# A cross-attention perceiver block on eight cores: the first attention with values in column halves, looks by VectorE in pairs, copies by ScalarE, and units and splits in a new order

### Which function is being tuned?

```python
def cross(query, key_value):                    # first attention, 16 heads of 32
    q = (query @ Wq + bq) ; k = (key_value @ Wk + bk) ; v = (key_value @ Wv + bv)
    attn = softmax(clip(einsum('bhqd,bhkd->bhqk', q, k) * D ** -0.5, -1e4, 1e4))
    attn = where(any(isnan(attn)), 1.0 / Nkv, attn)
    return einsum('bhqk,bhkd->bqhd', attn, v).reshape(B, Nq, Cq) @ Wo + bo

x = x + cross(_layernorm(x), ctx_768)
x = x + attn(_layernorm(x), w_qkv, w_out, ...)  # 32 heads of 32 over the 64 latents, then a layernorm
x = x + ffn(_layernorm(x), ...)                 # 512 -> 2048 -> 512, weights rounded to 8 bits by their maximum, low-rank parts
```

### Which lines change?

- The values product is made head by head: each head's 64 probability columns are the weights, its 33 value columns move, and the two heads' outputs go to rows 0 to 63 and 64 to 127 of the bank. The outputs are then taken by one instruction in place of two.
- All looks are VectorE's, seven pairs, after steps 0, 1, 2, 4, 6, 7 and 8; ScalarE has none.
- All copies of turned probabilities are ScalarE's.
- Units 8 to 15 come in another order of kinds, beside steps 2, 3, 4, 6, 7, 8, 9 and 10; step 5 has none.
- Two of the copies of high queries move from VectorE to ScalarE; the second context's split is done by chunks.
- The uniform values use the split weights in fp32r, all after step 11, and are turned by a matmul that adds the parts.
- The warm-up at the start has 24 matmuls in place of 9; the warming beside steps 13 to 15 is left out, and two stand behind the last step.
- x and the query weights are loaded earlier, the output weights later, those of the feed-forward part's second matrix earlier.

```diff
-        UNITS = [(kind, b, u) for b in range(B) for kind in ("keys", "values") for u in range(DC)]
-        BESIDE = {0: [6], 1: [7], **{n: [n + 6] for n in range(2, 10)}}
-        SEEN_BESIDE_BY_ACT = {1: (2,), 2: (3,), 3: (4,), 4: (5,), 6: (8,), 7: (9,), 8: (12,), 9: (13,)}
-        SEEN_BESIDE_BY_DVE = {0: 0, 6: 6, 8: 10}
+        UNITS = [(kind, 0, u) for kind in ("keys", "values") for u in range(DC)]
+        UNITS += [("values", 1, 0), ("keys", 1, 0), ("values", 1, 1), ("values", 1, 2), ("keys", 1, 1), ("values", 1, 3), ("keys", 1, 2), ("keys", 1, 3)]
+        BESIDE = {0: 6, 1: 7, 2: 8, 3: 9, 4: 10, 6: 11, 7: 12, 8: 13, 9: 14, 10: 15}
+        SEEN_AFTER_MAXIMUM = {0: 0}
+        SEEN_AFTER_CLAMP = {2: 4}
+        SEEN_LAST = {1: 2, 4: 6, 6: 8, 7: 10, 8: 12}
...
-            for i in (1, 2):
-                sp.dma_start(wk_raw[:, :, WK_PARTS[i]], a["wk"][:, :, WK_PARTS[i]]).then_inc(wk_loaded[i], DMA)
+            sp.dma_start(wk_raw[:, :, WK_PARTS[1]], a["wk"][:, :, WK_PARTS[1]]).then_inc(wk_loaded[1], DMA)
             sp.dma_start(resid[:], a["x"]).then_inc(x_loaded, DMA)
+            sp.dma_start(wk_raw[:, :, WK_PARTS[2]], a["wk"][:, :, WK_PARTS[2]]).then_inc(wk_loaded[2], DMA)
             sp.dma_start(col_biases[:], a["col_biases"]).then_inc(cols_loaded, DMA)
+            sp.dma_start(wq[:], a["wq"]).then_inc(wq_loaded, DMA)
             sp.dma_start(wv_raw[:], a["wv"]).then_inc(wv_loaded, DMA)
-            sp.dma_start(wq[:], a["wq"]).then_inc(wq_loaded, DMA)
...
+            sp.wait_ge(scores_ready, PAIRS)
+            sp.dma_start(wout[:], a["wout"]).then_inc(wout_loaded, DMA)
             sp.wait_ge(scores_ready, B * PAIRS)
-            sp.dma_start(wout[:], a["wout"]).then_inc(wout_loaded, DMA)
+            sp.wait_ge(uniform_turned, 1)
+            for i in range(4):
+                sp.dma_start(wpj_raw[:, 4 * i:4 * i + 4, 0:D], a["wpj"][:, 4 * i:4 * i + 4, :]).then_inc(wpj_loaded[i], DMA)
             sp.wait_ge(piece_ready, 2)
             sp.dma_start(bfc_raw[:], a["b_fc"]).then_inc(bfc_loaded, DMA)
-            for i in range(4):
-                sp.dma_start(wpj_raw[:, 4 * i:4 * i + 4, 0:D], a["wpj"][:, 4 * i:4 * i + 4, :]).then_inc(wpj_loaded[i], DMA)
...
+            for r in (2, 3):
+                act.copy(high_queries(r, r ^ 2), queries(r)).then_inc(q_is_high, 1)
...
+            def high_context(c):
+                act.activation(cth[1][:, c, :], ctx_raw[1][:, c, :], ACT.Copy, accum_out=ctxsum[:, c, 1:2]).then_inc(ctx_high, 1)
+            act.wait_ge(ctx1_loaded, DMA)
+            high_context(0)
+            high_context(1)
...
                 exponentials(n)
-                if n > BY_SCALAR:
+                if n in BESIDE:
+                    unit(BESIDE[n])
+                if n >= 1:
                     copy_turned(n - 1)
-                for w in BESIDE.get(n, ()):
-                    unit(w)
-                for i in SEEN_BESIDE_BY_ACT.get(n, ()):
-                    see_rest(i)
+                if n == 0:
+                    high_context(2)
...
                 if n + 1 < N:
                     maximum(n + 1)
-                if 0 < n <= BY_SCALAR:
-                    copy_turned(n - 1)
+                if n in SEEN_AFTER_MAXIMUM:
+                    see_rest(SEEN_AFTER_MAXIMUM[n])
                 clamp(n)
-                for w in BESIDE.get(n, ()):
-                    unit(w)
+                if n in SEEN_AFTER_CLAMP:
+                    see_rest(SEEN_AFTER_CLAMP[n])
+                if n in BESIDE:
+                    unit(BESIDE[n])
+                if n in SEEN_LAST:
+                    see_rest(SEEN_LAST[n])
                 if n == 0:
-                    dve.wait_ge(ctx_high, 2 * CC)
-                    low(ctl[1][:], ctx_raw[1][:], cth[1][:], ctx_low)
+                    for c in range(CC):
+                        dve.wait_ge(ctx_high, CC + c + 1)
+                        low(ctl[1][:, c, :], ctx_raw[1][:, c, :], cth[1][:, c, :], ctx_low)
+                if n == 4:
                     dve.tensor_scalar(ctxmean[:], ctxsum[:], 1.0 / S, None, ALU.mult).then_inc(mean_ready, 1)
-                if n in SEEN_BESIDE_BY_DVE:
-                    see_rest(SEEN_BESIDE_BY_DVE[n])
+                    dve.wait_ge(mean_ready, 1)
+                    dve.tensor_copy(mean_parts[:, :, 0, :], ctxmean[:]).then_inc(mean_ready, 1)
+                    dve.wait_ge(mean_ready, 2)
+                    low(mean_parts[:, :, 1, :], ctxmean[:], mean_parts[:, :, 0, :], mean_ready)
+                    dve.wait_ge(ident_ready, 2)
+                    dve.tensor_tensor(both_parts[:], ident[0:2 * B, 0:B], ident[0:2 * B, B:2 * B], ALU.add).then_inc(mean_ready, 1)
                 if n % 4 == 2 and n > 4:
                     take_outputs(n // 4 - 1)
-                if n == 12:
+                if n == 13:
                     dve.wait_ge(uniform_summed, 1)
-                    dve.tensor_copy(uniform_rows[:], U[0][0:B, :]).then_inc(uniform_copied, 1)
+                    dve.tensor_copy(uniform_rows[:], U[0][0:2 * B, :]).then_inc(uniform_copied, 1)
...
-            keep_warm(9)
+            keep_warm(24)
...
             def weighted_values(n):
                 b, j, g = n // PAIRS, n % PAIRS, n // 4
-                pe.wait_ge(*turned_copied(n))
+                pe.wait_ge(probs_copied, n + 1)
                 pe.wait_ge(v_ready, 4 * b + 4)
                 if j % 4 == 0 and g >= 2:
-                    pe.wait_ge(out_taken, 2 * (g - 1))
+                    pe.wait_ge(out_taken, g - 1)
                 for c in range(SC):
-                    pair = vals[b][:, c].rearrange("p (g e j) d -> p g j e d", g=2, e=2)[:, j // 4, j % 4]
-                    mm = pe.matmul(O_ps[g % 2][:, (j % 4) * 2 * VW:(j % 4 + 1) * 2 * VW], probsT[n % 2][:, c * P:(c + 1) * P], pair,
-                                   start=(c == 0), stop=(c == SC - 1))
+                    for e in range(2):
+                        head = vals[b][:, c].rearrange("p (g e j) d -> p g j e d", g=2, e=2)[:, j // 4, j % 4, e]
+                        mm = pe.matmul(O_ps[g % 2][own(e), (j % 4) * VW:(j % 4 + 1) * VW], probsT[n % 2][:, c * P + e * Q:c * P + (e + 1) * Q], head,
+                                       start=(c == 0), stop=(c == SC - 1))
                 mm.then_inc(pv_ready, 1)
...
             def uniform_values(c):
-                pe.wait_ge(mean_ready, 1)
+                pe.wait_ge(mean_ready, 4)
                 pe.wait_ge(*used_up(len(UNITS) - 2))
-                mm = pe.matmul(U[0][0:B, :], ctxmean[:, c, :], wv_raw[:, c, :], start=(c == 0), stop=(c == CC - 1))
+                for wv in (wvh, wvl):
+                    mm = pe.matmul(U[0][0:2 * B, :], mean_parts[:, c].rearrange("p i b -> p (i b)"), wv[:, c, :], start=(c == 0 and wv is wvh), stop=(c == CC - 1 and wv is wvl))
...
-                    mm = pe.transpose(U[0][:, DC * Q + k * B:DC * Q + (k + 1) * B], uniform_rows[:, k * P:(k + 1) * P], ident[0:B, 0:B])
+                    mm = pe.matmul(U[0][:, DC * Q + k * B:DC * Q + (k + 1) * B], uniform_rows[:, k * P:(k + 1) * P], both_parts[:], start=True, stop=True)
...
-                for w in BESIDE.get(n, ()):
-                    unit(w)
-                if n >= 13:
-                    pe.wait_ge(*used_up(len(UNITS) - 1))
-                    keep_warm(2, U[1])
+                if n in BESIDE:
+                    unit(BESIDE[n])
                 if n >= 1:
                     turn_probs(n - 1)
                 if n >= 2:
                     weighted_values(n - 2)
-                if 10 <= n < 10 + CC:
-                    uniform_values(n - 10)
+                if n == 11:
+                    for c in range(CC):
+                        uniform_values(c)
                 if n == 13:
-                    turn_uniform()
+                    pe.wait_ge(*used_up(len(UNITS) - 1))
                     turn_outputs(0)
                     turn_outputs(1)
+                if n == 14:
+                    turn_uniform()
...
+            keep_warm(2, S_ps[0])
             turn_probs(N - 1)
             weighted_values(N - 2)
```

More of the change, by code:

```diff
@@ L44 @@
 RING = 6
-BY_VECTOR = (0, 6, 10)
 VW = DH + 1
-BY_SCALAR = 10
-NANS = B * PAIRS + RESTS - len(BY_VECTOR)
+NANS = B * PAIRS + RESTS // 2
 QMAX = 127.0
@@ L105, in perceiver @@
         ctxsum, ctxmean, uniform = place("ctxsum", [P, CC, B]), place("ctxmean", [P, CC, B]), place("uniform", [P, DC, B])
+        mean_parts, both_parts = place("mean_parts", [P, CC, 2, B], F32R), place("both_parts", [2 * B, B])
         lowest = place("lowest", [P, 1])
@@ L158, in perceiver @@
         keys = [None, early.place("keys1", [P, PAIRS, S], F32R)]
-        uniform_rows = early.place("uniform_rows", [B, D])
+        uniform_rows = early.place("uniform_rows", [2 * B, D])
         work_at = keep.at
@@ L190, in perceiver @@
         cols_loaded, rows_loaded, rows_copied = sem("cols_loaded"), sem("rows_loaded"), sem("rows_copied")
```

(90 more changed lines are left out.)

14 lines of the change are left out of this document (1 added, 13 removed).

### Where does the old version spend its time?

The page is one execution under the profiler, slowest core; times in us unless marked ns, Lnnn a source line. Parts: engine busy times, 40 slices in busy tenths (PEclk is TensorE's granted clock), DMA queues, the critical chain, the costliest instruction groups (busy, mean ns, idle before and its releaser), DMA issues.

```text
span 163.1 us, 2770 instructions; the slowest of 8 cores (159.0 to 163.1 us)
## 1 busy us (share of the span) xinstructions
PE 151.8 (93%) x1064; PEld 124.5 (76%) x1064; DVE 116.0 (71%) x216; ACT 97.6 (60%) x173; POOL 21.9 (13%) x27
## 2 busy tenths in 40 slices
PE   7696899799999999699999999999999999899993
PEld 7454697588888888565997769998647889778992
DVE  0447869899888997574564489835939949999543
ACT  3456759759999881886360041114589899893500
POOL 8201000000000000000000053000824531700000
PEclk9999999999999999999998799999999999999999
DMA  4899999955999979999999999889971000000001
GB/s 111 154 297 346 330 344 328 334 208 167 273 272 323 343 281 294 297 303 344 350 321 338 352 340 346 273 225 354 345 289 57 0 0 0 0 4 0 0 0 64
DMA packets 8884, 36.72 MB, mean 225 GB/s; under 512 B 868, under 2 KB 2404, under 8 KB 7112
## 3 DMA queue, kind: packets, MB, share of 16 engines
q1 hardware_dynamic: 8872, 36.55, 69.3%
HBM read 36.29 MB, written 0.26 MB: 224 GB/s over the span
## 4 chain that ended last, share of the span: by engine, by line
issue 50%; PE 36%; DMA 5%; DVE 4%; SPq 2%; POOL 1%; ACT 0%; POOLq 0%
PE banks L1063 9%; PE banks L1192 5%; DMA resid<-x_dram 5%; PE banks L1169 5%; PE banks L1071 4%; PE banks L1134 4%; DVE stats L583 1%; PE banks L1116 1%; PE banks L1091 1%; PE banks L930 1%; PE banks L1182 1%; PE banks L1104 1%; PE banks L924 1%; POOL rstd L363 1%; SPq L302 1%
## 5 line engine op out<-in xcount | busy, mean ns | idle before, releaser
L363 POOL TENSOR_TENSOR rstd<-variance,power 128x1 f32<-128x1 f32 x4 | 3.3, 821 | 95.9 <-DVE variance L590 95.9
L976 PE MATMUL banks<-vals,probsT 128*128 128x66 f32 x128 | 16.2, 267 | 0.0
L406 ACT ACTIVATE rest<-rest 128x1792 f32<-128x1792 f32 x8 | 13.6, 1703 | 3.2 <-DMA rest<-rest_dram 3.0
L976 PEld LDWEIGHTS banks<-vals,probsT 128*128 128x128 f32 x128 | 15.6, 192 | 0.0
L1063 PE MATMUL banks<-xnT,wqkv 128*128 128x128 f32 x128 | 14.7, 276 | 0.0
L930 PE MATMUL banks<-ones 128*128 128x128 f32 x88 | 13.6, 309 | 1.0 <-DVE ones L624 1.0
L1063 PEld LDWEIGHTS banks<-xnT,wqkv 128*128 128x128 f32 x128 | 14.4, 192 | 0.1
L930 PEld LDWEIGHTS banks<-ones 128*128 128x128 f32 x88 | 12.6, 220 | 2.3 <-issue 1.1
L655 DVE TENSOR_REDUCE rawmax<-banks 128x1 f32<-128x512 f32 x16 | 11.0, 690 | 3.4 <-PE banks L958 3.2
L612 DVE SCALAR_TENSOR_TENSOR keys<-banks,col_biases,keys 64x512 fp32r<-64x512 f32 x16 | 12.0, 750 | 1.9 <-ACT keys L414 1.4
L915 PE MATMUL banks<-cth,wkh 128*128 128x512 f32 x24 | 10.6, 444 | 2.4 <-DVE ctl L604 1.6
(11 more groups left out here) (175 smaller groups left out, 343.8 us busy)
## 6 DMA issues: line engine op xcount, KB each, us to landing
rest<-rest_dram SPq DMA_DIRECT2D x14, 896.0 KB, 13.0
wqkv<-wqkv_dram SPq DMA_DIRECT2D x6, 1024.0 KB, 14.2
wfc_raw<-wfc_dram SPq DMA_DIRECT2D x4, 1024.0 KB, 23.1
wpj_raw<-wpj_dram SPq DMA_DIRECT2D x4, 1024.0 KB, 13.3
wout<-wout_dram SPq DMA_DIRECT2D x1, 2048.0 KB, 26.2
wq<-wq_dram SPq DMA_DIRECT2D x1, 1024.0 KB, 12.3
wo<-wo_dram SPq DMA_DIRECT2D x1, 1024.0 KB, 14.4
ctx_raw<-ctx_dram SPq DMA_DIRECT2D x3, 256.0 KB, 4.8
```

Of the source, the lines that this page charges most:

```text
L406: act.activation(rest[(i + 2) % RING][:], rest[(i + 2) % RING][:], ACT.Copy, scale=0.0, accum_out=nansum[:, B * PAIRS + k - 1:B * PAIRS + ...
L976: mm = pe.matmul(O_ps[g % 2][:, (j % 4) * 2 * VW:(j % 4 + 1) * 2 * VW], probsT[n % 2][:, c * P:(c + 1) * P], pair, start=(c == 0), stop=(c ...
```

### What were the times without the change?

| what | value |
| --- | --- |
| median of 3 runs | 167.27 us |
| lowest and highest | 165.28 and 174.17 us |
| profiled execution, its own time | 164.88 us |
| profiled execution, span of the slowest core | 163.1 us |
| spans of the eight cores | 159.0 to 163.1 us |
| granted clock of the cores | 0.979 to 1.0 |
| PE busy | 151.8 us (93%) |
| PEld busy | 124.5 us (76%) |
| DVE busy | 116.0 us (71%) |
| ACT busy | 97.6 us (60%) |
| POOL busy | 21.9 us (13%) |
| DMA | 36.72 MB, mean 225 GB/s |

### What was predicted before the run?

TensorE was taken to bound the first attention, with VectorE the limit in its busy stretch. Gains of 1.7, 2.9, 1.5 and 1.2 us made 7.3 us, less 1 us for looks: 161.0 us expected, between 156.5 and 166.0.

### Faster or slower?

The edit saved 3.1% of the run time.

| | before | after |
| --- | --- | --- |
| median | 166.28 us (4 runs) | 159.73 us (159.42 to 160.65, 4 runs) |
| span, slowest core | 163.1 us | 157.6 us |
| spans of the cores | 159.0 to 163.1 us | 154.9 to 157.6 us |
| PE busy | 151.8 us | 150.1 us |
| DVE busy | 116.0 us | 115.5 us |

The ratio of the times is 0.969, with a 95% interval of 0.962 to 0.977: 5.1 us of 166.28 (0.0306 x 166.28). It is made of the executions that were not lengthened by a lower clock on one die, so it isn't the quotient of the two medians. On another chip the kernel after stood at 0.9645 (0.953 to 0.976) of the kernel before, 161.05 against 167.26 us.

What follows compares the result with a forecast made beforehand.

Steps and rivals of the forecast that it cites:

- TensorE sets the pace: First attention, about 27 to 87 us: TensorE sets the pace, busy all of the time between 35 and 67 us.
- The product gives 0.42 us a step: Values product of the first attention: one step's product goes from 1.00 us to an estimated 0.58 us, giving back 0.42 us.
- VectorE becomes the limit in the busy stretch and takes 1.7 us back: From 35 to 67 us: VectorE needs 30.3 us against TensorE's 28.6 us, so the stretch gives 1.7 us, not 3.4.
- Uniform values and warming give 2.7 us: Last seven steps of the first attention: uniform values shrink from 3.1 to 1.5 us; four fewer warming matmuls give 1.2 us.
- The start is worth nothing: Start of the kernel: the longer warm-up and the reordered loads count as nothing.
- Looks between a maximum and its clamp cost 1 us: Steps where a 2 us look precedes the clamp and TensorE has nothing buffered: 1 us taken off the gain.
- What ScalarE loses in looks and gains in copies stays off the path: First attention: ScalarE's lost looks and gained copies stay off the path, with no time counted for them.
- Slower, since TensorE waits out each look: First attention, strongest way to slower: TensorE waits out seven looks, 14.1 us, ending near 171 us; slower by over 2%: 0.10.

### Why was the prediction right, and which of its terms were not?

The main cause: the first attention keeps TensorE busy almost without a gap, and the change takes work and waits off TensorE in three places. Each was put back alone in the kernel after, and the stretch that it acts on was measured: the values product with the taking of its outputs 2.5 us, the start 1.85 us, the uniform values with the warming 1.5 us. Together 5.9 us. The rest of the change, the new order of units with the new division of looks and copies, costs about 0.2 us (below). The stages of the two kernels differ by 5.6 us, their times by 5.1 us on one chip and 5.9 us on another (3.06% of 166.28 and 3.55% of 167.26 us). The forecast of 161.0 us, 6.3 us of gain, was right in its way and nearly in size, but by terms that are off in both directions: the product and the uniform values with the warming were counted 3.3 us too high, the start, 1.85 us, was counted as nothing, and 1 us was taken off for looks that cost little. That the total came so near is in part luck.

- **TensorE sets the pace.** Right. It was busy 32.00 of 32 us from 35 to 67 us before, and 31.51 after. What the start gained wasn't lost behind it: with the old start the stretch from the second scores to the last product took 50.76 us, with the new one 50.71 us.
- **The product gives 0.42 us a step.** This is the term that was most mis-sized: the gain is 0.13 us. The prediction took busy times, 1.00 us for the old product and an estimated 0.58 us for the new. The busy time of a group of matmuls holds the tail of the last one, which overlaps with what follows. From start to start the old product holds TensorE 0.81 us and the new one 0.59 us. And 0.09 us more pass between the transposes and the new product (0.53 against 0.44 us). With sixteen steps that is 2.1 us, with the taking of the outputs 2.5 us, where 4.6 us had been counted. The estimate for the new form itself, from the second attention's product that alternates halves, was good: 0.58 us against 0.66 us busy and 0.59 us from start to start. The Trainium skill, in TensorEngine Tiling (Array Packing), section Key Properties, says that changing the tiling mode drains the engine; the 0.09 us, which appear when 64-column weights follow 128-column ones and not with the old product, agree with it. The same section has tiles working independently, with their weight loads in parallel. By that page, alternation should pay, and the trace agrees: with the two halves' matmuls alternating a step's product holds TensorE 0.59 us, and 0.84 us with the halves one after the other.
- **VectorE becomes the limit in the busy stretch and takes 1.7 us back.** Wrong. It had been worked out as 30.3 us of work against TensorE's 28.6 us. VectorE was busy 27.84 of 32 us after, TensorE 31.51 us. The saving on TensorE was smaller than thought, so that there was nothing for VectorE to limit; and the new order of units moves one unit behind a step with none, so the stretch isn't the same work. The two errors, on the product and on VectorE, partly cancel: the stretch of the old kernel was given 1.7 us, and eight products save 1.0 us.
- **Uniform values and warming give 2.7 us.** Too high, in part by the same reading: 1.5 us measured. The old products of the uniform values hold TensorE 0.95 us each from start to start, the six new matmuls 0.23 us each, 2.85 against 1.39 us in all; of the warming's 1.44 us 0.55 us are left; but the turning of the uniform rows grows from 0.33 to 0.98 us, which the prediction left out. The rows add up to 1.7 us, the stretch moved by 1.5 us.
- **The start is worth nothing.** Wrong, and the largest omission: 1.85 us when it alone was put back. The first scores start 0.9 us earlier in the median of the cores, and the second another 0.9 us, because ScalarE makes two of the copies of high queries: TensorE's wait for VectorE there goes from 1.09 to 0.21 us. Of the first 0.9 us the query weights are the smaller part: the slowest core had waited 0.66 us for them, but five of the eight not at all. In the median of the cores the projection of the queries starts 0.8 us earlier (17.50 against 18.32 us) although the first unit starts 1.0 us later (9.00 against 8.00 us). On a core with a granted clock of 1.00 in the profile's rows both times, matmuls of that unit stand 0.43 us apart behind the nine warming matmuls and 0.23 us apart behind the 24; first before, then after:

```profile
9.52 0.63 PE L915 MATMUL banks<-ctl,wkh 128*128 128x512 f32 x1
9.95 0.63 PE L915 MATMUL banks<-cth,wkh 128*128 128x512 f32 x1
```

```profile
9.37 0.39 PE L908 MATMUL banks<-cth,wkl 128*128 128x512 f32 x1
9.61 0.40 PE L908 MATMUL banks<-ctl,wkh 128*128 128x512 f32 x1
```

This points to the longer warming, but no run has it alone. Nothing behind takes the gain back, since the steps follow TensorE.

- **Looks between a maximum and its clamp cost 1 us.** Not seen. On a core where no look waited for its load, TensorE was busy 51.92 of the 52 us from 30 to 82 us. What did cost time is a late load. The kernel after took 50.71 us from the second scores to the last product on one chip and 52.17 us on another, 1.4 us more. On the chip with 52.17 us VectorE stood 1.6 us for the load of a late pair of looks and TensorE then for clamps; on the other it didn't wait for a load. The waits of one core of each, from 58 to 72 us; first the one with the late load:

```profile
PEld banks L960 <- DVE probs L656: 1.9, 3, 1.0
DVE rest L610 <- DMA rest<-rest_dram: 1.6, 1, 1.6
```

```profile
PEld banks L960 <- DVE probs L656: 0.5, 1, 0.5
```

The kernel before pays the same for its own late load, there of a look on ScalarE: 55.0 to 55.5 us for the stretch on five cores, and 53.67 us on the two without it. The wait on its slowest core:

```profile
ACT rest L406 <- DMA rest<-rest_dram: 3.0, 1, 3.0
```

- **What ScalarE loses in looks and gains in copies stays off the path.** Wrong for the new kernel. With looks and copies divided as before, everything else as after, the same stretch took 52.50 to 52.85 us on the cores without a late load, in place of 50.71 us. A look of 1.7 us on ScalarE delays the exponentials that TensorE's next scores wait for as soon as a step has no unit beside it. With the old order of units the same division cost nothing up to the eleventh scores. So the new division pays for the new order, and net of it brings nothing. Held like against like, from the second scores to the projection, the kernel before takes 55.74 us and the kernel after 51.92 us on cores without a late load, 57.2 and 53.4 us on cores with one: 3.8 us both times. The product (2.5 us) and the uniform values with the warming (1.5 us) make 4.0 us, so that by subtraction order and division together cost about 0.2 us; no run has the two alone.
- **Slower, since TensorE waits out each look.** It didn't: with two buffers of each step and the units beside, TensorE stayed busy over looks of 2.02 us (51.92 of 52 us, as above).

What stays open: the longer warming at the start and the order of the loads were not measured apart, nor was the new order of units alone; and why pieces come late on one chip and not on another is not shown.

### What carries over to other kernels?

In a stream that keeps TensorE full, take what a group of matmuls costs from the start of one group to the start of the next, never from its busy time. Before work is moved from one engine to another, look for steps that have nothing long beside them: there a long independent instruction on either engine lands on the chain. Before two medians are compared, see whether the cores fall into groups, here with and without a late load, and hold like against like. And an engine's wait ahead of a stage that runs at its pace is worth its full length, however small it looks beside the stage.

### What did the runs show of the hardware?

- Two products with 64 weight columns each, whose outputs go to different halves of the partitions, overlap only when they alternate: 16 records in 0.59 us alternating, 0.84 us one half after the other.
- Sixteen records of 33 moving columns take 0.59 us, 0.037 us each; 32 records of 64 moving columns in the same form take 1.08 us from start to start in the second attention, 0.034 us each. Moving half as many columns brought nothing in this form.
- In the second attention, from 100 to 116 us, the mean granted clock was 0.82 to 0.96 by core in all six profiles of the experiments, and 1.00, so 2.4 GHz, in the first profile of the kernel after. In stretches of 1 us it stood at 0.81, and at 1.00 on either side: for about 15 us on cores 0 to 3, and for 5 to 8 us on cores 4 to 7. TensorE had been busy 7.65 to 8.00 of the 8 us ahead of it in the experiments and 8.00 there, and in both was busy 16.00 of the 16 us of the stretch. The lower clock lengthened what follows the first attention from 65.9 us to between 66.7 and 68.6 us, whatever the kernel.
